# A vision tower block on one core: the first normalisation's upper channels written once and transposed by two 64-column products, low parts of the projection weights by column range, the last embedding tile in two column halves

## The chip, the cores and the metric

One NeuronCore of one Trainium2 chip. The metric is the device time of one execution in microseconds, median of the runs. TensorE (PE, with its weight loads, PEld), VectorE (DVE), ScalarE (ACT), GpSimd (POOL) and the DMA queues run side by side and are tied by semaphores alone.

## The reference, cut to what matters

16 images of 3 x 96 x 96 become 16 x 36 = 576 tokens of 192 channels; one block of a gated long-convolution layer and one of a mixture of experts follow.

```python
h = patches(x) @ W.T + b                                # 576 x 768 by 768 x 192
xn = (h - mean(h)) / sqrt(var(h) + 1e-5)                # first normalisation, over 192 channels
x_proj, z, v1, v2 = split(xn @ w_in + b_in, 4)          # 192 -> 768
y = conv(x_proj, filt) * v1 * v2 * silu(z)              # filt: 64 taps' basis @ w_filt, 36 tokens long
h = h + (y + depthwise3(xn)) @ w_out + b_out
xn2 = layernorm(h)
p, i = top2(softmax(xn2 @ router_w + router_b))
h = h + sum over the 2 experts: p * (gelu(xn2 @ w1[e] + b1[e]) @ w2[e] + b2[e])
```

## The kernel before, in words

**Tokens and channels.** The 576 tokens are five tiles `t` of 128, 128, 128, 128 and 64 rows (`TT`). Token-major tensors (`h_s`, `xn`) have tokens on the partitions. The products behind the normalisation need channels on the partitions, so each tile is transposed by TensorE against an identity (in the pack `pk128`, "pk" in the profile). The 192 channels are 128 (`DA`) and 64 (`DB`). The upper 64 stand twice, at partitions 0 to 63 and again at 64 to 127: `xn` is 256 wide, its last 128 columns hold channels 128 to 191 twice, and two transposes per tile write a bank of PSUM as 128 x 2 x 128.

**High and low parts.** Products of fp32 on the way to the end are made of fp32r products (in the profile of kernel instructions of type fp32r, one record each): x = `xth` + `xtl`, w = `win_h` + `win_l`, and `five()` (line 1054) adds five products: high x high, high x low and low x high for the lower 128 channels (w_h[:, 0], w_l), and two for the doubled upper ones. For these, `win_h[64:128, 1]` holds the low part of the upper weights, and `xth[:, 1]` and `xtl[:, 1]` the doubled channels, so that one product of 128 rows gives two terms. Embedding, transposes and filter spectrum are plain fp32; a plain fp32 product shows as two records of TensorE, each with its own weight load.

**Order.** Each engine's order is written out by hand in the program of its block; there is no scheduler. TensorE, from the start: 8 warm-up products, `embed(0)`, `embed(1)`, `embed(2)`, `transpose(0, 0)`, `embed(3)`, `transpose(0, 1)`, `embed(4)`, `transpose(0, 2)`, `filter_spectrum`, `project(0)`, `transpose(0, 3)`, `gate(0, 0)`, `gate(0, 1)`, `project(1)`, `transpose(0, 4)`, `forward(0)`, `gate(0, 2)`, `gate(0, 3)`, `forward(1)`, `gate(0, 4)`, and so on through the layer; from about 39 us the loop over the experts' 36 steps.

- `embed(t)` (line 1078): six products over 768 pixels, 192 moving columns, stationary 128 (tile 4: 64) columns, into bank t % 2.
- VectorE `embed(t)` (line 726) adds the bias to `h_s`, then `stats`: L714, L718, and for tiles 3 and 4 (`ROOTED`) L721 adds epsilon. Tiles 0 to 2 get their deviation from ScalarE (`deviation`, L527) and a reciprocal (L733), tiles 3 and 4 a power on POOL (L428). `normalise(t)` writes `xn` with L735 (channels 0 to 127) and L737 (128 to 191, twice).
- ScalarE's `cut_tile` (L542) copies a transposed tile from PSUM into `xth`, `keep` (L547) into `xt32`; VectorE's `cut` (L751) makes `xtl`. Further on `low_win_a` (L767) and `low_win_b` (L771) make the low parts of all 768 columns of the weights, each in one operation.
- `project(p)`: ten fp32r products for 2 x 72 tokens, columns 0 to 191 of the weights; it waits for `split[0]` (the `xtl` of its tokens) and `win_lo`. ScalarE L609 and VectorE `low_project` (L781) take its bank. `forward(p)` transforms it by three products; VectorE `spectrum(p)` (L789, two operations) multiplies by the filter's spectrum, and `forward(p + 1)` waits for that (`spec_mul`), since both use bank 5.
- `gate(h, m)`: for the half h of the tokens, 288 moving columns, five fp32r products each on the columns that `GATE_COL` gives (192 to 319, 320 to 447, 448 to 575, 576 to 703, 704 to 767); m = 4 has 64 columns. `inverse(h, k)` (L1153) has 72 moving columns, with k = 1 64 stationary ones, in plain fp32.
- POOL makes `fwd_l` (L472) and the low parts of `w1`, L402 and L404; both and VectorE's own pair L761 and L762 read and write SBUF alone.

## Time and profile before

| | |
|---|---|
| Median of 3 runs | 101.67 us (101.65 to 102.01) |
| The profiled execution's own time | 101.5 us |
| Its span, first to last instruction | 99.7 us |
| Granted TensorE clock, mean | 1.00 |
| Busy in the span: PE / PEld | 94.8 us (95%) / 88.3 us (89%) |
| DVE / ACT / POOL | 76.5 us (77%) / 61.9 us (62%) / 61.6 us (62%) |
| Chain that ended last, by engine | PE 80%, DVE 9%, DMA 5% |
| HBM read / written | 7.94 MB / 0.44 MB |

The profile shows one execution. Busy times are shares of the span; engines run side by side, so they add up to more than it. A record's duration on TensorE is longer than the distance to the next record, since products are pipelined: 128-column transposes last 0.27 us and start 0.11 us apart. The distance between starts is what a record costs. The times in the timelines count from the start of the span; the bracket behind a row tells idle time of the engine ahead of it and who ended that.

### The profile page before, as it was taken

How to read it: one execution, taken by the hardware profiler on the slowest of the kernel's cores; microseconds unless marked ns; L12 is line 12 of the kernel's file. 1: busy time of each engine (PE TensorE's matmuls, PEld its weight loads, DVE VectorE, ACT ScalarE, POOL GpSimd, SP SyncE). 2: the span in 40 equal slices, each digit the busy share in tenths (PEclk: the TensorE clock that was granted, in tenths of full speed). 3: DMA queues.
4: the chain of work that ended last, by engine and by line, in shares of the span. 5: the costliest groups of instructions: out<-in, count | busy, mean ns of one | idle time of the engine just before them, and what ended most of it. 6: DMA issues, size and time to landing. Idle time of an engine off the chain costs nothing.

```text
span 99.7 us, 2157 instructions
## 1 busy us (share of the span) xinstructions
PE 94.8 (95%) x714; PEld 88.3 (89%) x714; DVE 76.5 (77%) x220; ACT 61.9 (62%) x144; POOL 61.6 (62%) x92
## 2 busy tenths in 40 slices
PE   5989999999999999999999999999999999999980
PEld 1379986999999998888999999999998999999970
DVE  3007799989999947999897947999975678788890
ACT  0531499689897779696899955446546543676000
POOL 7925025485969889996968262297785368649000
PEclk9999999999999999999999999999999999999999
DMA  2999999993000000000000000000020000000003
GB/s 18 376 408 411 312 367 392 397 389 124 0 0 3 7 0 0 0 0 10 0 0 0 0 0 7 3 0 0 0 79 0 7 0 3 0 0 0 0 7 99
DMA packets 4275, 8.52 MB, mean 85 GB/s; under 512 B 506, under 2 KB 1960, under 8 KB 4264
## 3 DMA queue, kind: packets, MB, share of 16 engines
q1 hardware_dynamic: 3654, 7.48, 21.0%
q10 hardware_dynamic: 578, 0.89, 2.4%
q8 instruction: 6, 0.10, 0.4%
q14 instruction: 5, 0.04, 0.2%
q0 software_dynamic: 32, 0.02, 0.1%
HBM read 7.94 MB, written 0.44 MB: 84 GB/s over the span
## 4 chain that ended last, share of the span: by engine, by line
PE 80%; DVE 9%; DMA 5%; issue 1%; ACT 1%; ACTq 0%; DVEq 0%
PE bank L1054 36%; PE bank L1261 6%; PE bank L1153 5%; DMA tokw_s<-tokw 5%; PE bank L1268 5%; PE bank L1267 5%; PE bank L1266 5%; PE bank L1264 3%; PE bank L1171 2%; PE bank L1172 2%; DVE st L714 1%; PE bank L1273 1%; PE bank L1078 1%; DVE xtl L751 1%; DVE h_s L726 1%; PE bank L1272 1%
## 5 line engine op out<-in xcount | busy, mean ns | idle before, releaser
L661 ACT ACTIVATE x_s<-bank,pk 128x256 f32<-128x256 f32 (+1 forms) x36 | 17.9, 498 | 17.3 <-PE bank L1054 17.2
L503 POOL TENSOR_TENSOR gmhl<-x_s,gmhl 128x256 fp32r<-128x256 f32 (+1 forms) x36 | 19.1, 558 | 12.0 <-ACT gmhl L675 12.0
L933 DVE SCALAR_TENSOR_TENSOR h_both<-bank,gt,h_both 128x192 f32<-128x192 f32 (+2 forms) x47 | 21.1, 472 | 5.5 <-PE bank L1275 2.8
L1054 PE MATMUL bank<-xth,w_h 128*128 128x256 f32 (+1 forms) x72 | 21.9, 310 | 0.0
L1054 PE MATMUL bank<-xtl,w_h 128*128 128x256 f32 (+1 forms) x72 | 20.1, 295 | 0.0
L675 ACT ACTIVATE gmhl<-x_s 128x256 fp32r<-128x256 f32 (+1 forms) x36 | 15.6, 437 | 0.5 <-PE bank L1268 0.5
L1054 PEld LDWEIGHTS bank<-xth,w_h 128*128 128x128 f32 x72 | 13.6, 188 | 0.8 <-ACT x_s L661 0.4
L1054 PEld LDWEIGHTS bank<-xtl,w_h 128*128 128x128 f32 x72 | 13.5, 188 | 0.0
L1268 PE MATMUL bank<-w_hl,gmhl 128*128 128x192 f32 (+1 forms) x42 | 11.5, 273 | 0.0
L1267 PE MATMUL bank<-w_hl,gmhl 128*128 128x192 f32 (+1 forms) x42 | 11.4, 272 | 0.0
L1266 PE MATMUL bank<-w_hl,gmhl 128*128 128x192 f32 (+1 forms) x42 | 11.4, 272 | 0.0
L1078 PE MATMUL bank<-tokw_s,x_s 128*128 128x192 f32 (+1 forms) x60 | 10.6, 329 | 0.4 <-DMA tokw_s<-tokw 0.3
L1078 PEld LDWEIGHTS bank<-tokw_s,x_s 128*128 128x128 f32 (+1 forms) x60 | 9.3, 179 | 1.8 <-DMA x_s<-xt 0.8
L1054 PE MATMUL bank<-xth,w_l 128*128 128x256 f32 (+1 forms) x36 | 10.6, 294 | 0.0
L1261 PE MATMUL bank<-w_hl,gmhl 128*128 128x384 f32 x32 | 9.8, 357 | 0.0
L919 DVE TENSOR_TENSOR gmhl<-x_s,gmhl 128x256 fp32r<-128x256 f32 (+1 forms) x18 | 8.2, 474 | 1.7 <-ACT gmhl L675 1.7
L440 POOL TENSOR_TENSOR ex<-euler,dl 128x16 f32<-128x16 f32 (+1 forms) x2 | 7.1, 3551 | 2.5 <-DVE dl L859 2.5
L1264 PE MATMUL bank<-w_hl,gmhl 128*128 128x192 f32 x32 | 8.1, 252 | 0.0
L1268 PEld LDWEIGHTS bank<-w_hl,gmhl 128*128 128x128 f32 (+1 forms) x42 | 7.9, 189 | 0.0
L1267 PEld LDWEIGHTS bank<-w_hl,gmhl 128*128 128x128 f32 (+1 forms) x42 | 7.9, 189 | 0.0
L1266 PEld LDWEIGHTS bank<-w_hl,gmhl 128*128 128x128 f32 (+1 forms) x42 | 7.9, 189 | 0.0
L1054 PEld LDWEIGHTS bank<-xth,w_l 128*128 128x128 f32 x36 | 6.8, 190 | 0.0
(159 smaller groups left out, 245.8 us busy)
## 6 DMA issues: line engine op xcount, KB each, us to landing
stage<-w SPq DMA_DIRECT2D x6, 384.0 KB, 9.9
stage<-w SPq DMA_DIRECT2D x6, 288.0 KB, 12.2
x_s<-xt SPq DMA_DIRECT2D x3, 384.0 KB, 6.1
win_s<-win SPq DMA_DIRECT2D x1, 768.0 KB, 8.0
x_s<-xt SPq DMA_DIRECT2D x3, 192.0 KB, 4.4
tokw_s<-tokw ACTq DMA_DIRECT2D x1, 384.0 KB, 4.9
tokw_s<-tokw ACTq DMA_DIRECT2D x1, 288.0 KB, 3.8
out<-h_both SPq DMA_DIRECT2D x3, 96.0 KB, 1.7
```

Source lines behind the costliest of these rows:

```text
L503: last = g.tensor_tensor(gmhl[:, i % RING, dst], whole[:, src], gmhl[:, i % RING, src].bitcast(f32), ALU.subtract)
L661: nc.scalar.activation(ge[:, i % GE_RING, :w], bank[6 + i % 2][:, :w], ACT.Gelu, bias=par_s[:, P_B1 + j:P_B1 + j + 1]).then_inc(gelu_done, 1)
L675: nc.scalar.activation(gmhl[:, i % RING, :w], src, ACT.Copy).then_inc(gmh_done, 1)
L919: last = v.tensor_tensor(gmhl[:, i % RING, dst], whole[:, src], gmhl[:, i % RING, src].bitcast(f32), ALU.subtract)
L933: return v.scalar_tensor_tensor(acc, src, gt[:n, t, e:e + 1], acc, ALU.mult, ALU.add)
L1054: last = mm(dst, a, b, start=start and k == 0, stop=stop and k == len(terms) - 1)
L1078: last = mm(bank[t % 2][:n, :D], x_s[:, KP * s + k * n:KP * s + (k + 1) * n], tokw_s[:, k, :], start=k == 0, stop=k == KP - 1)
L1261: mm(b[:n, :2 * D], high, w2_hl[:, j, :, :], start=opens, stop=False)
L1264: last = mm(acc, low, w2_hl[:, j, 0, :], start=False, stop=ends)
L1266: mm(acc, high, w2_hl[:, j, 0, :], start=opens, stop=False)
L1267: mm(acc, high, w2_hl[:, j, 1, :], start=False, stop=False)
L1268: last = mm(acc, low, w2_hl[:, j, 0, :], start=False, stop=ends)
```

## The change

- `xn` is written once: `normalise` on VectorE makes one operation of 192 columns, where there were two; its semaphore counts one per tile. POOL's waits are adapted.
- TensorE's first transposes (`n == 0`): the lower 128 channels as before; the upper 64 are multiplied with the identity twice, as ordinary fp32 products of 64 stationary columns, once into partitions 0 to 63 and once into 64 to 127. The second normalisation (`n == 1`) keeps its two transposes.
- `low_win_a` and `low_win_b` work on three column ranges, `WIN_COLS` 0 to 191, 192 to 447, 448 to 767; the later ranges stand further down in VectorE's order, and the gates 0 and 2 wait for theirs.
- `embed(4)`: its six products go in turn to rows 0 to 63 and 64 to 127 of the bank, as two sums of three; VectorE adds both, in two operations with a wait on `h_half` between them.
- ScalarE: `cut_tile(0, 0)` and `keep(0)` ahead of `deviation(2)`.

```diff
--- before.py
+++ after.py
@@ -71,6 +71,7 @@
 CHUNKS = [(0, 1), (2, 3, 4)]
+WIN_COLS = (slice(0, 192), slice(192, 448), slice(448, 768))
 EPS = 1e-5
 
 W2_STEPS = {4: (2, 3), 7: (4,), 9: (5,)}
@@ -464,14 +465,14 @@
                             xp_h[BROW:XROWS].rearrange("p r q d -> p (r q) d").bitcast(f32), ALU.subtract).then_inc(bias_lo, 1)
             pool.wait_ge(bias_lo, 1)
             pool.wait_ge(ld_w1[0], 16)
-            pool.wait_ge(xn_ready[0], 6)
+            pool.wait_ge(xn_ready[0], 3)
             g.tensor_copy(w1_h[:, :, :W1P], piece1(0)).then_inc(w1_first, 1)
             pool.wait_ge(powers_set, 1)
             inverse_deviation(0, 3)
             pool.wait_ge(fwd_hi, 1)
             g.tensor_tensor(fwd_l[:, :], fwd_s, fwd_h[:, :].bitcast(f32), ALU.subtract).then_inc(fwd_lo, 1)
             inverse_deviation(0, 4)
-            pool.wait_ge(xn_ready[0], 2 * NT)
+            pool.wait_ge(xn_ready[0], NT)
             low_w1(0)
             short(0)
             short(1)
@@ -567,10 +568,10 @@
             deviation(1)
             act.wait_ge(ld_win, 16)
             cut_high(win_h[:, 0, :], win_s[:, 0, :], win_hi)
+            cut_tile(0, 0, tr_done, 2)
+            keep(0, 2)
             deviation(2)
             cut_high(win_h[:, 1, :], win_s[:, 1, :], win_hi)
-            cut_tile(0, 0, tr_done, 2)
-            keep(0, 2)
             cut_tile(0, 1, tr_done, 3)
             keep(1, 3)
             load_table(ACT.Silu)
@@ -723,7 +724,12 @@
             def embed(t):
                 rows = TT[t][1]
                 dve.wait_ge(tok_done, t + 1)
-                v.tensor_tensor(h_s[:rows, t, :], bank[t % 2][:rows, :D], tokb_s[:rows, :], ALU.add).then_inc(h_ready, 1)
+                op = v.tensor_tensor(h_s[:rows, t, :], bank[t % 2][:rows, :D], tokb_s[:rows, :], ALU.add)
+                if stacks(t):
+                    op.then_inc(h_half, 1)
+                    dve.wait_ge(h_half, 1)
+                    op = v.tensor_tensor(h_s[:rows, t, :], bank[t % 2][rows:2 * rows, :D], h_s[:rows, t, :], ALU.add)
+                op.then_inc(h_ready, 1)
                 stats(0, (t,), h_s)
 
             def normalise(t):
@@ -732,11 +738,8 @@
                     dve.wait_ge(sd_ready[0], t + 1)
                     v.reciprocal(rs[0][:rows, t:t + 1], sd[0][:rows, t:t + 1]).then_inc(rs_ready[0], 1)
                 dve.wait_ge(rs_ready[0], t + 1)
-                v.tensor_scalar(xn[:rows, t, :DA], h_s[:rows, t, :DA], mv[0][:rows, t, 0:1], rs[0][:rows, t:t + 1],
+                v.tensor_scalar(xn[:rows, t, :D], h_s[:rows, t, :], mv[0][:rows, t, 0:1], rs[0][:rows, t:t + 1],
                                 ALU.subtract, ALU.mult).then_inc(xn_ready[0], 1)
-                v.tensor_scalar(xn[:rows, t, DA:].rearrange("p (a d) -> p a d", a=2),
-                                h_s[:rows, t:t + 1, DA:].broadcast_to([rows, 2, DB]), mv[0][:rows, t, 0:1],
-                                rs[0][:rows, t:t + 1], ALU.subtract, ALU.mult).then_inc(xn_ready[0], 1)
 
             def cut(n, t):
 
@@ -762,13 +765,15 @@
                 v.tensor_tensor(w1_h[64:128, 1, c], piece1(q)[64:128, 1], w1_h[64:128, 1, c].bitcast(f32),
                                 ALU.subtract).then_inc(w1_lo[q], 1)
 
-            def low_win_a():
+            def low_win_a(k):
                 dve.wait_ge(win_hi, 1)
-                v.tensor_tensor(win_l[:, :], win_s[:, 0, :], win_h[:, 0, :].bitcast(f32), ALU.subtract).then_inc(win_lo, 1)
-
-            def low_win_b():
+                c = WIN_COLS[k]
+                v.tensor_tensor(win_l[:, c], win_s[:, 0, c], win_h[:, 0, c].bitcast(f32), ALU.subtract).then_inc(win_lo, 1)
+
+            def low_win_b(k):
                 dve.wait_ge(win_hi, 2)
-                v.tensor_tensor(win_h[64:128, 1, :], win_s[64:128, 1, :], win_h[64:128, 1, :].bitcast(f32),
+                c = WIN_COLS[k]
+                v.tensor_tensor(win_h[64:128, 1, c], win_s[64:128, 1, c], win_h[64:128, 1, c].bitcast(f32),
                                 ALU.subtract).then_inc(win_lo, 1)
 
             def low_project(p):
@@ -969,18 +974,22 @@
             embed(1)
             normalise(1)
             embed(2)
-            low_win_a()
+            low_win_a(0)
             normalise(2)
             embed(3)
-            low_win_b()
+            low_win_b(0)
             cut(0, 0)
             cut(0, 1)
             normalise(3)
+            low_win_a(1)
+            low_win_b(1)
             cut(0, 2)
             embed(4)
             low_project(0)
             cut(0, 3)
             normalise(4)
+            low_win_a(2)
+            low_win_b(2)
             first_gate_b(0)
             low_project(1)
             spectrum(0)
@@ -1075,14 +1084,16 @@
                     if t == 0 and k in FIRST:
                         pe.wait_ge(ld_x0[FIRST.index(k)], 16)
                         pe.wait_ge(ld_tokw[FIRST.index(k)], 16)
-                    last = mm(bank[t % 2][:n, :D], x_s[:, KP * s + k * n:KP * s + (k + 1) * n], tokw_s[:, k, :],
-                              start=k == 0, stop=k == KP - 1)
+                    parts = 2 if stacks(t) else 1
+                    row = n * (k % parts)
+                    last = mm(bank[t % 2][row:row + n, :D], x_s[:, KP * s + k * n:KP * s + (k + 1) * n], tokw_s[:, k, :],
+                              start=k < parts, stop=k >= KP - parts)
                 last.then_inc(tok_done, 1)
 
             def transpose(n, t, b, done):
 
                 rows = TT[t][1]
-                pe.wait_ge(xn_ready[n], 2 * t + 2)
+                pe.wait_ge(xn_ready[n], (n + 1) * (t + 1))
                 if n == 0 and t >= 2:
                     pe.wait_ge(xt_ready, t - 1)
                 if n == 1 and t == 0:
@@ -1095,7 +1106,12 @@
                     pe.wait_ge(split[1], t - 1)
                 dst = transposed(b, rows)
                 nc.tensor.transpose(dst[:, 0], xn[:rows, t, 0:DA], ident_s[:rows, :rows])
-                nc.tensor.transpose(dst[:, 1], xn[:rows, t, DA:], ident_s[:rows, :rows]).then_inc(done, 1)
+                if n == 0:
+                    for row in (0, DB):
+                        last = mm(dst[row:row + DB, 1], xn[:rows, t, DA:D], ident_s[:rows, :rows], start=True, stop=True)
+                else:
+                    last = nc.tensor.transpose(dst[:, 1], xn[:rows, t, DA:], ident_s[:rows, :rows])
+                last.then_inc(done, 1)
 
             def project(p):
 
@@ -1128,8 +1144,8 @@
                 i = 5 * h + m
                 if m == 0:
                     pe.wait_ge(split[0], tile_of((h + 1) * HALF - 1) + 1)
-                if i == 0:
-                    pe.wait_ge(win_lo, 2)
+                if i in (0, 2):
+                    pe.wait_ge(win_lo, 4 + i)
                 if i >= 2:
                     j = i - 2
                     if j % 5 == 0:
```

TensorE from the first transpose to the first projection, in the kernel before (L1097 and L1098 are the two transposes of a tile, L1078 `embed`, L1065 the filter spectrum):

```order
L1097 MATMUL bank<-pk,xn 128x128
L1098 MATMUL bank<-pk,xn 128x128
L1078 MATMUL bank<-tokw_s,x_s 128x192 x6
L1097 MATMUL bank<-pk,xn 128x128
L1098 MATMUL bank<-pk,xn 128x128
L1078 MATMUL bank<-tokw_s,x_s 64x192 x6
L1097 MATMUL bank<-pk,xn 128x128
L1098 MATMUL bank<-pk,xn 128x128
L1065 MATMUL bank<-pk 108x192 x2
```

The same stretch of the changed kernel, where the lines have moved: L1108 is the transpose, L1111 the 64-column products, L1089 `embed`, L1074 the filter spectrum.

```order
L1108 MATMUL bank<-pk,xn 128x128
L1111 MATMUL bank<-pk,xn 64x128 x2
L1089 MATMUL bank<-tokw_s,x_s 128x192 x6
L1108 MATMUL bank<-pk,xn 128x128
L1111 MATMUL bank<-pk,xn 64x128 x2
L1089 MATMUL bank<-tokw_s,x_s 64x192 x6
L1108 MATMUL bank<-pk,xn 128x128
L1111 MATMUL bank<-pk,xn 64x128 x2
L1074 MATMUL bank<-pk 108x192 x2
```

Each second transpose has become two products of 64 rows of output; `embed(4)` has as many products as before. Tiles 3 and 4 are changed alike, further on.

VectorE from the low parts `xtl` of tiles 0 and 1 to the first gate, in the kernel before (L767 and L771, the low parts of the weights, both stand ahead of it):

```order
L751 TENSOR_TENSOR xtl<-xt,xth 128x2x128 x2
L735 TENSOR_SCALAR xn<-h_s,mv,rs 128x128
L737 TENSOR_SCALAR xn<-h_s,mv,rs 128x128
L751 TENSOR_TENSOR xtl<-xt,xth 128x2x128
L726 TENSOR_TENSOR h_s<-bank,tokw_s 64x192
L714 BN_STATS st<-h_s 64x6
```
```order
L781 TENSOR_TENSOR xp_l<-bank,xp_h 72x384
L751 TENSOR_TENSOR xtl<-xt,xth 128x2x128
L735 TENSOR_SCALAR xn<-h_s,mv,rs 64x128
L737 TENSOR_SCALAR xn<-h_s,mv,rs 64x128
L798 SCALAR_TENSOR_TENSOR u_b<-bank,pk,zs_b 64x288
```

And in the changed kernel (L754 is `xtl`, L741 `xn`, L771 and L776 the weights' low parts, L727 and L731 the two adds of `embed`, L786 `low_project`, L803 the first gate):

```order
L754 TENSOR_TENSOR xtl<-xt,xth 128x2x128 x2
L741 TENSOR_SCALAR xn<-h_s,mv,rs 128x192
L771 TENSOR_TENSOR win_l<-win_s,win_h 128x256
L776 TENSOR_TENSOR win_h<-win_s,win_h 64x256
L754 TENSOR_TENSOR xtl<-xt,xth 128x2x128
L727 TENSOR_TENSOR h_s<-bank,tokw_s 64x192
L731 TENSOR_TENSOR h_s<-bank,h_s 64x192
L715 BN_STATS st<-h_s 64x6
```
```order
L786 TENSOR_TENSOR xp_l<-bank,xp_h 72x384
L754 TENSOR_TENSOR xtl<-xt,xth 128x2x128
L741 TENSOR_SCALAR xn<-h_s,mv,rs 64x192
L771 TENSOR_TENSOR win_l<-win_s,win_h 128x320
L776 TENSOR_TENSOR win_h<-win_s,win_h 64x320
L803 SCALAR_TENSOR_TENSOR u_b<-bank,pk,zs_b 64x288
```

Four pieces of 256 and 320 columns and the second add have moved in; one `xn` of each tile is gone. The pieces of 192 columns stand where the 768-column operations stood.

## Rows read from the trace of the kernel before

**Rows 1.** Windows: stretch, engines' busy us (instructions), granted clock, DMA share, GB/s.
```profile
17.00:37.00 20.00, 20.00 (x171) 19.12 (x172) 17.63 (x44) 16.86 (x38) 14.80 (x22) 1.00 0.33 123
37.00:99.00 62.00, 59.64 (x467) 57.65 (x465) 49.76 (x148) 36.91 (x91) 38.30 (x52) 1.00 0.03 9
```

**Rows 2.** Chain of waits, its last piece ahead of 17 us: start us, us, what.
```profile
16.18 0.77 DVE xtl L751 x2
```

**Rows 3.** Timeline of PE, 11 to 17 us: start us, us, instruction.
```profile
11.23 0.27 PE L1098 MATMUL bank<-pk,xn 128*128 128x128 f32 x1
11.34 2.12 PE L1078 MATMUL bank<-tokw_s,x_s 128*128 128x192 f32 x12
13.29 0.27 PE L1097 MATMUL bank<-pk,xn 128*128 128x128 f32 x1
13.40 0.27 PE L1098 MATMUL bank<-pk,xn 128*128 128x128 f32 x1
13.60 2.17 PE L1078 MATMUL bank<-tokw_s,x_s 128*64 128x192 f32 x12
15.70 0.33 PE L1097 MATMUL bank<-pk,xn 128*128 128x128 f32 x1
15.86 0.27 PE L1098 MATMUL bank<-pk,xn 128*128 128x128 f32 x1
15.97 0.81 PE L1065 MATMUL bank<-pk 65*108 65x192 f32 x4
17.00 0.31 PE L1054 MATMUL bank<-win_h,xth 128*72 128x192 f32 x1 [0.21 <-DVE xtl L751]
17.15 0.25 PE L1054 MATMUL bank<-win_l,xth 128*72 128x192 f32 x1
```

**Rows 4.** Timeline of DVE, 12 to 27 us.
```profile
12.46 0.93 DVE L767 TENSOR_TENSOR win_l<-win_s,win_h 128x768 fp32r<-128x768 f32 x1
...
15.20 0.96 DVE L771 TENSOR_TENSOR win_h<-win_s,win_h 64x768 fp32r<-64x768 f32 x1
...
16.86 0.34 DVE L735 TENSOR_SCALAR xn<-h_s,mv,rs 128x128 f32<-128x128 f32 x1
...
17.38 0.42 DVE L751 TENSOR_TENSOR xtl<-xt,xth 128x256 fp32r<-128x256 f32 x1
17.71 0.34 DVE L726 TENSOR_TENSOR h_s<-bank,tokw_s 64x192 f32<-64x192 f32 x1
...
21.12 0.56 DVE L781 TENSOR_TENSOR xp_l<-bank,xp_h 72x384 fp32r<-72x384 f32 x1 [0.35 <-ACT xp_h L609]
21.59 1.01 DVE L789 TENSOR_TENSOR x_s<-bank,spec_s 108x384 f32<-108x384 f32 x2
...
25.71 0.94 DVE L762 TENSOR_TENSOR w_h<-stage,w_h 64x384 fp32r<-64x384 f32 x1
```

**Rows 5.** Timeline of PE, 22 to 24 us.
```profile
22.70 0.39 PE L1122 MATMUL bank<-xp_h,fwd_h 97*108 97x384 f32 x1
...
23.27 0.30 PE L1054 MATMUL bank<-xth,win_h 128*64 128x288 f32 x1
23.41 0.29 PE L1054 MATMUL bank<-xth,win_l 128*64 128x288 f32 x1
```

**Rows 6.** Timeline of PE, behind 64-column products of L1153.
```profile
36.25 0.33 PE L1097 MATMUL bank<-pk,xn 128*128 128x128 f32 x1
36.42 0.27 PE L1098 MATMUL bank<-pk,xn 128*128 128x128 f32 x1
```

**Rows 7.** Timeline of PE, 27.6 to 28.3 us: 64-column products one after another.
```profile
27.35 1.15 PE L1153 MATMUL bank<-pk,x_s 108*64 108x72 f32 x15
```

**Rows 8.** Timeline of POOL.
```profile
15.31 1.28 POOL L428 TENSOR_TENSOR rs<-mv,minus_half 128x1 f32<-128x1 f32 x1 [0.22 <-DVE mv L721]
...
18.91 0.55 POOL L428 TENSOR_TENSOR rs<-mv,minus_half 64x1 f32<-64x1 f32 x1 [0.84 <-DVE mv L721]
20.29 1.01 POOL L402 TENSOR_TENSOR w_l<-stage,w_h 128x384 fp32r<-128x384 f32 x1 [0.83 <-DVE xn L737]
```

More of the change, by code:

```diff
@@ L239, in build @@
             sem, ["b2_blank", "sel_blank", "ghl_blank", "second_blank", "folded"])
-        eps_set, lg_set, spec_ev, h_ready, h2_ready, ones_set = map(
-            sem, ["eps_set", "lg_set", "spec_ev", "h_ready", "h2_ready", "ones_set"])
+        eps_set, lg_set, spec_ev, h_half, h_ready, h2_ready, ones_set = map(
+            sem, ["eps_set", "lg_set", "spec_ev", "h_half", "h_ready", "h2_ready", "ones_set"])
         xt_ready, nb_ready = sem("xt_ready"), sem("nb_ready")
```

## The prediction

> **What bounds the kernel now.** I read the windows first [rows 1]: from 17 to 37 us TensorE is busy 20.00 of 20.00 us, from 37 to 99 us 59.64 of 62.00, at the full granted clock (1.00, which is 2.4 GHz), while VectorE is busy 17.63 of the 20. So whatever delays TensorE after 17 us delays the end. Then the chain of waits [rows 2]: its last piece ahead of 17 us is VectorE's `xtl`, at 16.18 for 0.77 us, and the projection, which waits for that, follows at 17.00 [rows 3]; 80% of the whole chain is TensorE's. So VectorE decides when the first projection starts, and TensorE all that follows. Then TensorE's timeline just ahead: it hardly waits there either. Its last product of the filter spectrum (L1065: four records from 15.97, 0.163 us apart) lets the next start at 16.62; the projection starts at 17.00. **VectorE costs 0.38 us there, no more**, plus 0.06 us for a stream that starts anew (17.00 to 17.15, where later records are 0.09 apart). 0.44 us is all that a lighter VectorE can give back at this place unless TensorE's own work ahead of it shrinks. Last, VectorE's timeline [rows 4]: past 17 us it is nearly as full as TensorE, with 0.35 us idle before L781 at 21.12. `spectrum(0)` (L789, two operations from 21.59) ends at about 22.6 and `forward(1)`, which waits for it, starts at 22.70 [rows 5]: VectorE is close behind the bound there.
>
> The profiled execution took 101.5 us around a span of 99.7; the median of the runs is 101.67. I add the sum to both: the forecast lies between.
>
> **TensorE, before the projection.** Each record here is one of two that a plain fp32 product makes; a transpose makes one. What counts is from start to start.
>
> - Transposes. One costs 0.11 us (11.23 to 11.34). The second of each tile is replaced by two 64-column products with 128 moving columns: four records. A record of 192 columns takes 0.163 us (11.34 to 13.29 for twelve), so one of 128 takes 0.109. One after the other that is 0.44 us, +0.33 for each 128-row tile. If the first record of the lower half runs beside the second of the upper half, it is three times 0.109, +0.22.
> - The change between 128- and 64-column fp32 products. At 13.40 a transpose starts, and the 64-column product of `embed(4)` only at 13.60: 0.20 instead of 0.11. Its twelve records end at 15.70, 2.10 us for twelve at 0.163 (1.96). After them the transposes are 0.16 apart instead of 0.11 [rows 3]. Together 0.29 us for going in and out, **0.145 us each way**. The other place agrees: behind the 64-column products of L1153 the transposes again stand 0.17 apart, 36.25 to 36.42 [rows 6]. Products of fp32r with 64 columns don't pay it: 23.27 to 23.41, 0.14, with the 108-column products of `forward(1)` just ahead (22.70), and no gap [rows 5]. The new products are plain fp32, and transposes stand before them, so I charge it. The Trainium skill (TensorEngine Tiling (Array Packing), Tiling Modes) says that changing the tiling mode drains TensorE, while moving between tiles of one mode doesn't; by that rule, the trace agrees with it at 13.60 and 15.70 and not at 23.27.
> - So `transpose(0)` costs +0.22 and two changes, 0.29: +0.51. `transpose(1)` +0.22, since `embed(4)` follows it in 64 columns and the change that stood there only moves ahead. `transpose(2)` +0.51.
> - `embed(4)`: six products of two records, 12 x 0.163 = 1.96 us. They now alternate between rows 0 to 63 and 64 to 127 of the bank. If a product's first record runs beside the last one's second, that is seven steps, 1.14 us, -0.81; if nothing overlaps, 0. No row has two products in different column halves. The nearest, `embed(4)` itself, is the serial end. What speaks for the other end: 64 columns leave half of the array free, the halves share no output partition, and the weight loads aren't the limit, for 15 records of 64-column products with 72 moving columns take 1.15 us at L1153, some 0.06 apart [rows 7]. I take the overlap, as a choice and not as a row, and keep both ends. The Trainium skill (TensorE: Matmul & The Clock Gate, Packing small matmuls) has such column tiles run concurrently and gives 2.38x for three; no row here shows it.
>
> Sum: 0.51 + 0.22 - 0.81 + 0.51 = +0.43. TensorE is free at 16.62 + 0.43 = 17.05 and the projection starts there, without the anew-start's 0.06: **0 gained or lost** at this place. The 2 us that VectorE saves ahead of it can't be cashed.
>
> **TensorE, after it.** `transpose(3)` stands between fp32r products of 128: +0.51. `transpose(4)` has 64 moving columns: records at no less than the 0.06 of rows 7, three of them for one of 0.11 (+0.07), and one more change of shape (rows and columns both 64 instead of rows alone), 0.145: +0.22. Its way in and out I take as paid already, as it has 64 rows now too; if not, +0.29 more. **TensorE is 0.72 us later (0.05 - 0.06 + 0.51 + 0.22) from 21 us on.**
>
> **VectorE.** Ahead of the projection it loses 0.84 to 0.28 us for `win_l`, 0.98 to 0.28 for `win_h`, and one of two `xn` operations per tile. Low parts by a line through 256 elements at 0.33 (17.38) and 768 at 0.84 (12.46): 192 cost 0.28, 256 cost 0.34, 320 cost 0.40. An `xn` of 192 elements lies between the 0.26 of one of 128 and the 0.38 of L726; I take 0.30 for what took 0.52. But VectorE then waits: `tok_done` of `embed(3)` came at 13.46 and comes at 13.97, so L726 of tile 3 stays at 14.0, its variance at 15.1, and POOL's power for it ends near 16.59 [rows 8] as now. `xn(3)` starts at about 16.64 instead of 16.86. From there to `spectrum(0)`: -0.22 (start), +0.68 (the 256-column pieces), +0.38 (the second add of `embed(4)`, which also waits for the first; behind it stand `stats` and `low_project(0)`), +0.80 (the 320-column pieces), -0.44 (two `xn`), -0.35 (the idle time, now filled): **+0.85**. The last pieces run beside POOL's low pair (from 20.29) [rows 8], and beside POOL L762 took 0.97 us for 384 elements where the line says 0.46: up to +0.80 more, 1.65 in all. I stay near the lower end, +0.9, since L767 and the `xtl` rows, the most alike in form, are the uncontended ones. Since `forward(1)` has little slack to `spectrum(0)`, TensorE's lag becomes the larger of 0.72 and VectorE's. The gates' waits for the pieces cost nothing: `gate(0, 0)` would start at 18.65 and its pieces are there at about 17.7; `gate(0, 2)` at 22.1, its pieces at 21.3 to 22.1 (late only if both are contended).
>
> **ScalarE.** `cut_tile(0)` and `keep(0)` go ahead of `deviation(2)`: variance 2 comes 0.2 us earlier than now and the two copies (0.26 us each) follow the first `win_h` copy at once, so it starts within 0.1 us of now: 0. The table load and `cut_tile(2)` move back by the 0.5 us of `tr_done` 2, and VectorE comes to `cut(2)` later too (17.6 instead of 17.38): 0 to 0.1. POOL's copy of the first `w1` piece starts earlier, 0. No queue of transfers is touched.
>
> After `forward(1)` the bound is TensorE to the end [rows 1, 2], nothing is given back, and +0.9 us arrives: 101.5 + 0.9 = 102.4 by the profile, 102.57 by the median. **Forecast 102.5 us, slower by 0.8%**; its own range 102.2 to 103.3 (VectorE's two ends).
>
> **Rivals.**
> 1. *No overlap of column halves.* Each of four transposes costs 0.11 more, the last 0.06, `embed(4)` gives nothing (0.81): 0.72 + 1.31 = 2.03, **103.8 us**. For it: every row of the trace. Against it: nothing but the free half of the array.
> 2. *Faster: the halves run side by side in full and the change of shape is free here.* Then a pair of products takes the time of one: +0.11 for each of four transposes, nearly 0 for the last, and -0.98 for `embed(4)` (half of 1.96). The change of shape is charged seven times (two, none, two, two, one), so with a price d each TensorE's lag is 0.11 x 3 - 0.98 - 0.06 - 0.38 + 0.11 = -0.98 + 7d at most, cut to about -0.7 + 7d because VectorE has the second low part `xtl` only at 16.2; the point from which it decides is d = 0.1. It also needs POOL's power for tile 3, 1.28 us beside VectorE's long L771 but 0.55 us for tile 4 [rows 8], to fall to 0.55 beside the short piece: that takes 0.7 off VectorE's lag. With d = 0 and both, **101.0 us**. For: the fp32r rows pay nothing. Against: two places of plain fp32 show the price, and TensorE's rows start a product's two records one after the other.
> 3. *Full overlap, price paid.* TensorE's lag is -0.98 + 7 x 0.145 = +0.04, and VectorE's decides, 0.85 less what POOL's shorter power gives (up to 0.7): +0.2, **101.9 us**, no change that can be told.
>
> That the change doesn't do what it says is excluded: the order of instructions shows the products, the pieces and the split.
>
> **Chances.** Forecast 0.55, rival 1 0.20, rival 2 0.10, rival 3 0.15. About 0.5% (0.5 us) can be told from no change. Slower by more: 0.50 of the first, all of rival 1: 0.70; within: 0.05 of the first and 0.13 of rival 3: 0.18; faster: rival 2 and the rest of rival 3, 0.12. The range, 101.5 to 103.9, takes in all but the faster case.
>
> **What would show it.** The start of the first projection (17.0 by the forecast, 18.1 by rival 1, 16.2 by rival 2); the twelve records of `embed(4)` in 1.1 or 2.0 us; the distance from a transpose to the next product (0.20 for a change of shape); `forward(1)` at 23.4 to 23.7; VectorE idle ahead of `xn(3)`. The forecast is wrong if TensorE doesn't pay for the changes or if VectorE isn't close behind it at `forward(1)`.

## The result, and the profile after

The changed kernel takes **103.72 us** (median of 4 runs, 103.56 to 104.42) beside 101.84 us for the kernel before on the same chip: ratio **1.018, 95% interval 1.014 to 1.022**, slower. Each ratio here and below is taken against the kernel before on the same chip and leaves out slow, disturbed executions; the profiled ones of e6, e7 and e11 are such (1.1 to 1.9 us above their medians) and are read only up to `forward(1)`. The profiled execution took 103.57 us around a span of 101.8, 2.1 us more than the one before, at a granted clock of 0.996 (1.00 before): the clock is not where the time went.

Timeline of TensorE in the kernel after, 11 to 17 us; it answers to [rows 3]:

```profile
11.13 0.27 PE L1108 MATMUL bank<-pk,xn 128*128 128x128 f32 x1
11.34 0.44 PE L1111 MATMUL bank<-pk,xn 128*64 128x128 f32 x4
11.71 2.22 PE L1089 MATMUL bank<-tokw_s,x_s 128*128 128x192 f32 x12
13.76 0.27 PE L1108 MATMUL bank<-pk,xn 128*128 128x128 f32 x1
13.96 0.44 PE L1111 MATMUL bank<-pk,xn 128*64 128x128 f32 x4
14.23 1.15 PE L1089 MATMUL bank<-tokw_s,x_s 128*64 128x192 f32 x12
15.31 0.33 PE L1108 MATMUL bank<-pk,xn 128*128 128x128 f32 x1
15.57 0.44 PE L1111 MATMUL bank<-pk,xn 128*64 128x128 f32 x4
15.94 0.90 PE L1074 MATMUL bank<-pk 65*108 65x192 f32 x4
16.54 0.39 PE L1063 MATMUL bank<-win_h,xth 128*72 128x192 f32 x1
16.76 0.25 PE L1063 MATMUL bank<-win_l,xth 128*72 128x192 f32 x1
```

Two things are to be seen. The twelve records of `embed(4)` end after 1.15 us instead of 2.17, and the step takes 1.08 us from start to start (14.23 to 15.31). Six records of 0.163 are 0.98 and seven are 1.14. Taken bare, 1.08 lies between them, but the step also holds the change of shape behind it: twelve such records one after the other take 2.04 us in e9 below, 0.08 more than their 1.96. Six with that are 1.06; seven would be 1.22. So the halves run side by side in full. The transpose's pair says the same where the same shape follows: from 13.96 to 14.23 are 0.27 us, less than three records of 0.109 (0.33). And the change of shape is paid (11.13 to 11.34 is 0.21, not 0.11). So the projection starts at 16.54 instead of 17.00. Up to here the change **gains** 0.46 us, less 0.07 because the record behind the first follows after 0.22 instead of 0.15.

It is lost, and more, between 17 and 25 us. TensorE's waits of the kernel after, from 5 us to the end (us in total, times, longest):

```profile
PE bank L1138 <- DVE x_s L794: 0.5, 1, 0.5
PE bank L1063 <- DVE win_h L776: 0.4, 1, 0.4
PE bank L1063 <- DVE xp_l L786: 0.3, 1, 0.3
PE bank L1198 <- DVE xtl L754: 0.2, 1, 0.2
```

All three new ones are waits for VectorE. They lie at `project(1)`, `gate(0, 2)` and `forward(1)`; tile 4's transpose stands between:

```profile
19.99 0.28 PE L1063 MATMUL bank<-win_h,xth 128*72 128x192 f32 x1 [0.26 <-DVE xp_l L786]
...
21.05 0.27 PE L1108 MATMUL bank<-pk,xn 64*128 64x64 f32 x1
21.25 0.33 PE L1111 MATMUL bank<-pk,xn 64*64 64x64 f32 x4
21.52 0.42 PE L1138 MATMUL bank<-xp_h,fwd_h 97*108 97x384 f32 x1
...
22.67 0.40 PE L1063 MATMUL bank<-xth,win_h 128*128 128x288 f32 x1 [0.39 <-DVE win_h L776]
...
24.74 0.42 PE L1138 MATMUL bank<-xp_h,fwd_h 97*108 97x384 f32 x1 [0.47 <-DVE x_s L794]
```

The brackets tell less than what is lost, as a record's duration reaches past the point where the next could start. Starts tell it. Against the kernel before, the distance from the record ahead, and to the one behind, grew by 0.45 us at `project(1)`, 0.05 at tile 4's transpose, 0.65 at `gate(0, 2)` and 0.63 at `forward(1)`. That is 1.78 us behind VectorE. TensorE's own balance is small: 0.46 gained at the projection, 0.07 lost behind its first record, 0.46 lost at tile 3's transpose with the change back (17.57 to the second record of `gate(0, 0)` at 18.38; before, 17.95 to 18.30) and 0.20 at tile 4's, together +0.27.

`forward(1)` starts at 24.74; it was 22.70 [rows 5]. These 2.04 us arrive: the first product of the experts starts at 41.54 where it started at 39.48, and the span is 2.1 us longer. VectorE's timeline behind that, with POOL's under it, answers to [rows 4, 8]:

```profile
16.21 0.37 DVE L741 TENSOR_SCALAR xn<-h_s,mv,rs 128x192 f32<-128x192 f32 x1
16.50 0.42 DVE L771 TENSOR_TENSOR win_l<-win_s,win_h 128x256 fp32r<-128x256 f32 x1
16.95 0.42 DVE L776 TENSOR_TENSOR win_h<-win_s,win_h 64x256 fp32r<-64x256 f32 x1
17.41 0.43 DVE L754 TENSOR_TENSOR xtl<-xt,xth 128x256 fp32r<-128x256 f32 x1
17.75 0.34 DVE L727 TENSOR_TENSOR h_s<-bank,tokw_s 64x192 f32<-64x192 f32 x1
18.13 0.36 DVE L731 TENSOR_TENSOR h_s<-bank,h_s 64x192 f32<-64x192 f32 x1
...
19.29 0.55 DVE L786 TENSOR_TENSOR xp_l<-bank,xp_h 72x384 fp32r<-72x384 f32 x1
19.77 0.41 DVE L754 TENSOR_TENSOR xtl<-xt,xth 128x256 fp32r<-128x256 f32 x1
20.63 0.37 DVE L741 TENSOR_SCALAR xn<-h_s,mv,rs 64x192 f32<-64x192 f32 x1 [0.45 <-POOL rs L429]
20.92 0.48 DVE L771 TENSOR_TENSOR win_l<-win_s,win_h 128x320 fp32r<-128x320 f32 x1
21.43 1.19 DVE L776 TENSOR_TENSOR win_h<-win_s,win_h 64x320 fp32r<-64x320 f32 x1
22.65 0.52 DVE L803 SCALAR_TENSOR_TENSOR u_b<-bank,pk,zs_b 64x288 f32<-64x288 f32 x1
23.20 0.55 DVE L786 TENSOR_TENSOR xp_l<-bank,xp_h 72x384 fp32r<-72x384 f32 x1
23.68 1.01 DVE L794 TENSOR_TENSOR x_s<-bank,spec_s 108x384 f32<-108x384 f32 x2
```
```profile
15.26 0.68 POOL L429 TENSOR_TENSOR rs<-mv,minus_half 128x1 f32<-128x1 f32 x1 [0.47 <-DVE mv L722]
...
19.34 1.25 POOL L429 TENSOR_TENSOR rs<-mv,minus_half 64x1 f32<-64x1 f32 x1 [1.11 <-DVE mv L722]
21.08 1.19 POOL L403 TENSOR_TENSOR w_l<-stage,w_h 128x384 fp32r<-128x384 f32 x1 [0.48 <-DVE xn L741]
22.35 1.14 POOL L405 TENSOR_TENSOR w_h<-stage,w_h 64x384 fp32r<-64x384 f32 x1
```

VectorE is level with the kernel before when it adds tile 4 (17.75, was 17.71), late by 0.52 at `low_project(0)`, by 1.01 at `xn(4)`, and by 2.09 at `spectrum(0)` (23.68, was 21.59). The second jump holds an idle wait for POOL's power, which took 1.25 us instead of 0.55. The third holds the two pieces of 320 columns, 1.73 us from 20.92 to 22.65, of which the second took 1.19 us beside POOL's pair.

### The profile page after: what moved, and what is told of

It is laid out like the page before. It is cut to its first block, busy times and chain, and to the rows that moved or that the text cites. A ratio compares the mean times of both kernels' runs of the same rounds, so it can differ in the third digit from the quotient of the medians.

```text
span 101.8 us, 2188 instructions
## 1 busy us (share of the span) xinstructions
PE 96.4 (95%) x729; PEld 88.5 (87%) x729; DVE 77.0 (76%) x220; ACT 62.1 (61%) x144; POOL 61.2 (60%) x92
## 4 chain that ended last, share of the span: by engine, by line
PE 85%; DVE 4%; ACT 4%; issue 3%; POOL 2%; POOLq 0%
PE bank L1063 31%; PE bank L1089 9%; PE bank L1277 6%; PE bank L1169 5%; PE bank L1284 5%; PE bank L1283 5%; PE bank L1282 4%; PE bank L1069 4%; PE bank L1280 3%; PE bank L1187 2%; PE bank L1188 2%; PE bank L1289 1%; ACT L554 1%; POOL rs L429 1%; PE bank L1288 1%
## 5 line engine op out<-in xcount | busy, mean ns | idle before, releaser
L1089 PE MATMUL bank<-tokw_s,x_s 128*128 128x192 f32 (+1 forms) x60 | 10.0, 337 | 0.0
L1089 PEld LDWEIGHTS bank<-tokw_s,x_s 128*128 128x128 f32 (+1 forms) x60 | 8.9, 186 | 1.2 <-DMA x_s<-xt 0.8
```

What stands on the lines that cost most here:

```text
L1089: last = mm(bank[t % 2][row:row + n, :D], x_s[:, KP * s + k * n:KP * s + (k + 1) * n], tokw_s[:, k, :], start=k < parts, stop=k >= KP - parts)
```

## The experiments

Two theories. **VectorE's**: the end is set by the time at which VectorE finishes `spectrum(0)`; the loss is the second and third pieces, the second add, and POOL beside them. **TensorE's**: the added records and changes of shape set it. For each run the table gives the time, and when `forward(1)` starts against the kernel before, each counted from its own first `xn` (9.03 in the kernels before and after, 8.91 to 9.57 elsewhere, as the transfers ahead of it come), so that the start's own scatter is out.

| run | median us | ratio, 95% | so many us by ratio | `forward(1)` later by |
|---|---|---|---|---|
| after | 103.72 | 1.0181, 1.0139 to 1.0224 | 1.84 | 2.04 |
| e1 pieces whole | 102.27 | 1.0041, 1.0009 to 1.0074 | 0.42 | 0.59 |
| e2 POOL pair later | 104.93 | 1.0291, 1.0223 to 1.0358 | 2.96 | 1.33 |
| e3 split only | 102.48 | 1.0061, 1.0022 to 1.0100 | 0.62 | 0.77 |
| e4 products only | 102.89 | 1.0089, 1.0055 to 1.0123 | 0.91 | 1.22 |
| e5 pieces only | 102.98 | 1.0146, 1.0101 to 1.0192 | 1.49 | 1.14 |
| e6 tiles 3, 4 doubled | 104.09 | 1.0237, 1.0207 to 1.0268 | 2.41 | 2.48 |
| e7 pieces placed | 102.45 | 1.0052, 1.0029 to 1.0074 | 0.53 | 0.72 |
| e8 before, placed | 102.57 | 1.0069, 1.0045 to 1.0093 | 0.70 | 0.84 |
| e9 split undone | 103.80 | 1.0171, 1.0124 to 1.0218 | 1.75 | 1.71 |
| e10 before, upper pieces | 102.72 | 1.0057, 1.0032 to 1.0082 | 0.58 | 0.62 |
| e11 POOL pair waits | 103.59 | 1.0141, 1.0100 to 1.0181 | 1.44 | 1.33 |

In all but one run the two last columns agree within 0.4 us: what `forward(1)` loses is what the kernel loses. "From the same zero" below means counted so, with the first `xn` put at 9.03. The edits shown are cut to the lines that matter (`@@` stands for what is left out); the waits are adapted to them.

**e1: the low parts whole again, where they stood; the rest of the change kept.**

```diff
-WIN_COLS = (slice(0, 192), slice(192, 448), slice(448, 768))
+WIN_COLS = (slice(0, 768),)
@@
             normalise(3)
-            low_win_a(1)
-            low_win_b(1)
@@
             normalise(4)
-            low_win_a(2)
-            low_win_b(2)
```

> The changed kernel, but the low parts of the weights whole (768 columns) at the places that they have in the kernel before. Theory V (VectorE is late because 256- and 320-column pieces and the waits around them stand past the first projection): VectorE has both low parts xtl at about 16.8 us instead of 16.2, so the projection starts at 16.8, but low_project(0) is back near 18.9 (19.29 now), the first gate near 20.7 (22.65 now), and forward(1) starts at about 23.1 instead of 24.74: 102.1 us, 1.5 us below the changed kernel. Rival T (TensorE's products for the upper channels and their changes of shape are the price): these stay, and so does most of the 2 us: 103.2 us or more. Rival A (the second add of the last embedding tile delays VectorE): it stays too, 103 us or more.

1.0041, and TensorE has no bracketed wait between 15 and 27 us. The last pieces gone, VectorE's first gate starts at 21.18, having waited 0.32 for ScalarE. 1.4 of the 1.84 us go with the pieces, though TensorE's added work is all there and its projection even starts later (16.94 from the same zero). VectorE's theory holds for these. Up to 0.45 us of them may be POOL's power for tile 4, which takes 0.55 us here and not 1.25. The 0.59 us that `forward(1)` is still late are TensorE's added work behind the projection, 0.46 and 0.20 at tiles 3 and 4, less the 0.06 by which the projection is ahead of the kernel before.

**e2: POOL's pair behind its `short` steps.**

```diff
-            low_w1(0)
             short(0)
             short(1)
+            low_w1(0)
```

> The changed kernel with one move on POOL: its first pair of w1 low parts (L403, L405, from 21.08 us) stands behind the short convolution's additions. Theory C (VectorE's 320-column piece takes 1.19 us because POOL runs on SBUF beside it): the piece takes 0.45 to 0.5 us, the first gate and spectrum(0) come 0.7 us earlier, and so does forward(1): 102.9 to 103.1 us. If the piece is slow of itself (64 partitions, 320 columns), it keeps 1.19 us and the time stays at 103.6 us. If another wait takes over behind it, it falls to 0.5 us and the time falls by less than 0.3 us.

The contention is shown, and the remedy failed. VectorE in e2, then TensorE's longest waits:

```profile
21.30 0.49 DVE L776 TENSOR_TENSOR win_h<-win_s,win_h 64x320 fp32r<-64x320 f32 x1
```
```profile
PE bank L1108 <- ACT xn L601: 1.2, 1, 1.2
PE bank L1138 <- DVE x_s L794: 0.4, 1, 0.4
```

The same piece takes 0.49 us instead of 1.19, and `forward(1)` comes 0.7 us earlier than after. But POOL's own queue is late further on: two low pairs now stand ahead of the second normalisation's first power, which starts at 36.88 instead of 35.74, and TensorE waits 1.2 us for that normalisation's `xn`: in this run alone the two last columns part.

**e3: only the split of `embed(4)`, on the kernel before** (with VectorE's second add, not shown).

```diff
+                    parts = 2 if stacks(t) else 1
+                    row = n * (k % parts)
+                    last = mm(bank[t % 2][row:row + n, :D], ...
```

> The kernel before with the split of the last embedding tile alone. TensorE saves about 1.0 us ahead of the filter spectrum (15.64 instead of 16.62), but the projection still waits for VectorE's xtl, which ends at 16.94: it starts at 17.0 as before. The second add puts 0.38 us on VectorE ahead of low_project(0), and VectorE stood 0.1 us behind the bound at forward(1): +0.2 to +0.4 us, 101.9 to 102.1 us. A theory in which TensorE alone decides expects -0.4 us, 101.3.

TensorE frees about a microsecond ahead of the projection and spends it waiting there:

```profile
16.95 0.31 PE L1059 MATMUL bank<-win_h,xth 128*72 128x192 f32 x1 [1.19 <-DVE xtl L756]
```

What stays is VectorE's price, one more add and, here too, POOL's power in 1.25 us and `xn(4)` waiting 0.45 for it; TensorE then waits for `low_project(0)` and for `xn(4)`. Alone the split loses 0.6%, 0.6 us, where 0.2 to 0.4 us were expected and the long power was not.

**e4: only the transposes by two products, on the kernel before.**

```diff
+                if n == 0:
+                    for row in (0, DB):
+                        last = mm(dst[row:row + DB, 1], xn[:rows, t, DA:D], ident_s[:rows, :rows], start=True, stop=True)
```

> The kernel before with xn written once and the 64-column products alone (embed(4) whole, weights' low parts whole). TensorE: +0.36 us for each of tiles 0, 2, 3, some +0.1 for tile 1 and +0.25 for tile 4: the projection at 17.4 instead of 17.0, and 1.0 us of lag behind transpose(4). VectorE loses 0.2 us per tile and isn't late. 102.6 to 102.8 us. If the products' price on TensorE is hidden, 101.7.

Here TensorE does decide: it waits for nobody between 15 and 27 us, the projection starts at 17.59, `forward(1)` 1.22 us later than before, and VectorE idles (0.59, 0.58 and 0.36 us for ScalarE, which waits for TensorE). With the changes of shape around them the products cost TensorE 0.46 us at tiles 0 and 3, 0.44 at tile 2, 0.20 at tile 4 and 0.16 at tile 1, where `embed(4)` has 64 columns too (from start to start, against the kernel before, and at tile 2 against e5). VectorE's saving is worth nothing then.

**e5: only the pieces, on the kernel before** (the diff's parts on `WIN_COLS`, `low_win_a`, `low_win_b` and the gates).

> The kernel before with the low parts of the weights in three column ranges alone. Theory V: VectorE has xtl at about 15.9 us, TensorE is free at 16.62, so the projection starts 0.4 us earlier; but the four later pieces (0.34, 0.34, 0.40 us and one that takes up to 1.2 beside POOL) stand ahead of spectrum(0), which comes some 1.3 us later than before less the 0.35 us that was idle: forward(1) at 23.5 to 23.9 instead of 22.70, so +0.8 to +1.2 us: 102.5 to 103.0. Rival (the pieces only hurt together with the second add and the products): within 0.3 us of before.

1.0146, at least as dear as the products alone (the intervals overlap, and `forward(1)` is no later than in e4). The projection starts at 16.48, and yet `gate(0, 2)` and `forward(1)` wait for VectorE 0.33 and 0.48 us. VectorE's last piece, and POOL:

```profile
20.46 1.19 DVE L774 TENSOR_TENSOR win_h<-win_s,win_h 64x320 fp32r<-64x320 f32 x1
```
```profile
18.78 0.55 POOL L429 TENSOR_TENSOR rs<-mv,minus_half 64x1 f32<-64x1 f32 x1 [0.80 <-DVE mv L722]
20.11 1.19 POOL L403 TENSOR_TENSOR w_l<-stage,w_h 128x384 fp32r<-128x384 f32 x1 [0.79 <-DVE xn L738]
```

POOL's power is short here, and the long piece is there again.

**e6: the change, but `xn` of tiles 3 and 4 doubled and transposed as before.** It gives TensorE its old work for two tiles and VectorE one operation more for each.

```diff
-                if n == 0:
+                if n == 0 and t < 3:
```

> The changed kernel, but tiles 3 and 4 with xn written twice and transposed as before; tiles 0 to 2 with the products. TensorE gets back 0.35 us at tile 3 and about 0.25 us at tile 4, VectorE pays 0.2 us for each. Theory V: VectorE decides at forward(1), so the time is not better: 103.7 to 104.1 us. Rival T (TensorE's products behind the first projection are what the end sees): 103.1 us or less.

1.0237: not faster than after (1.0181; the intervals overlap), and `forward(1)` is 0.44 us later, though TensorE has less to do. By TensorE's theory it had to be faster.

**e7: the change with the pieces placed otherwise**: `win_l` whole behind `embed(2)`, and `win_h`'s pieces ahead of `embed(3)`, behind `normalise(3)` and ahead of `normalise(4)`, while VectorE would wait for POOL's power.

```diff
-                c = WIN_COLS[k]
+                c = slice(0, 4 * D)
@@
+            low_win_b(0)
             embed(3)
-            low_win_b(0)
@@
             normalise(3)
-            low_win_a(1)
             low_win_b(1)
@@
             cut(0, 3)
+            low_win_b(2)
             normalise(4)
-            low_win_a(2)
-            low_win_b(2)
```

> The changed kernel with the same low parts in other places on VectorE: the lower weights' part whole behind the third tile's statistics, where VectorE waits for ScalarE; the upper ones' first piece ahead of the fourth embed, the second behind normalise(3), the last ahead of normalise(4), where VectorE waits 0.45 us for POOL. Theory V: about 0.45 + 0.5 us of pieces are gone from the stretch and the last one is no longer beside POOL's pair (0.7 us): forward(1) comes 1.5 to 1.9 us earlier, 101.9 to 102.2 us. If TensorE's own lag decides then, it is +0.2 us against before, 101.9. Rival A (the second add and the slow power for tile 4 keep VectorE late): 102.6 us.

1.0052: 1.3 of the 1.84 us come back by moving the pieces and by joining `win_l`'s three into one, ahead of the projection; this run does not part the two. The last piece takes 0.49 us at 20.52, POOL's pair comes behind it, and no wait of TensorE is bracketed from 15 to 27 us. Yet the 0.72 us at `forward(1)` are not all TensorE's own. TensorE's timeline, and VectorE's:

```profile
19.88 0.29 PE L1061 MATMUL bank<-xtl,win_h 128*128 128x288 f32 x1
20.30 0.28 PE L1061 MATMUL bank<-win_h,xth 128*72 128x192 f32 x1
...
21.12 0.25 PE L1061 MATMUL bank<-win_h,xtl 128*72 128x192 f32 x1
21.47 0.27 PE L1106 MATMUL bank<-pk,xn 64*128 64x64 f32 x1
```
```profile
19.60 0.55 DVE L786 TENSOR_TENSOR xp_l<-bank,xp_h 72x384 fp32r<-72x384 f32 x1
...
21.04 0.37 DVE L741 TENSOR_SCALAR xn<-h_s,mv,rs 64x192 f32<-64x192 f32 x1
```

`project(1)` comes 0.42 us behind the record ahead, where 0.13 would do, and 0.15 behind the end of `low_project(0)`, just as in after, where the bracket names it. Tile 4's transpose comes 0.35 behind its record (before: 0.18), right behind `xn(4)`. Together that is 0.46 us for VectorE, and TensorE's own share is again some 0.27. That is the run's rival A in part: the second add and the long power (1.25 us here too) keep VectorE late, and the time, 102.45, is nearer to its 102.6 than to the 101.9 to 102.2 expected.

**e8: the same placement on the kernel before**, with neither products nor split.

> The kernel before with these placed pieces alone (no products, no split). VectorE has the second xtl at about 16.3 us, so the projection starts at TensorE's 16.62 instead of 17.0 (-0.4 us); 0.95 us of pieces stand behind it, 0.35 us of which fill idle time, and tile 4's add isn't doubled. Theory V: forward(1) 0 to 0.3 us earlier than before, 101.4 to 101.7 us. If the slow power for tile 4 shows here too (1.25 us for 0.55), 102.0 to 102.3 us.

1.0069, slower than both cases of the expectation. The projection starts 0.5 us earlier than before from the same zero (16.44 in its own), and nothing is left of it: `gate(0, 0)` waits 0.42 us for `xtl`, POOL's power for tile 4 takes 1.16 us, `xn(4)` is at 20.63 (before: 19.62), and its transpose waits 0.31 us for it. The last piece stands between that power's end (20.49) and `xn(4)`.

**e9: the change without the split** (and so without VectorE's second add, not shown).

```diff
-                    parts = 2 if stacks(t) else 1
-                    row = n * (k % parts)
+                    last = mm(bank[t % 2][:n, :D], ...
```

> The changed kernel with the last embedding tile whole again (six products one after the other, one add). TensorE pays about 1.1 us more ahead of the first projection, which starts near 17.6 us instead of 16.54; VectorE is rid of the second add (0.38 us) and perhaps of the slow power for tile 4 (0.55 us instead of 1.25), ahead of low_project(0) and the gates. Theory V: the end follows VectorE, so the time does not grow although TensorE has 1.1 us more: 103.0 to 103.7 us, with forward(1) at 24.2 to 24.7 us. A theory in which TensorE's work ahead of the projection counts expects 104.5 us or more.

TensorE has a microsecond more, the projection starts at 17.49 from the same zero (after: 16.54), and the time is that of after (1.0171; `forward(1)` 0.33 us earlier). The timeline of TensorE:

```profile
14.69 2.11 PE L1082 MATMUL bank<-tokw_s,x_s 128*64 128x192 f32 x12
16.73 0.33 PE L1101 MATMUL bank<-pk,xn 128*128 128x128 f32 x1
```

The same twelve records without the alternation take 2.04 us from start to start, 1.08 with it. It is the two halves that overlap. The microsecond that they save is worth nothing in the changed kernel, where the split also costs VectorE its second add (0.38 us); POOL's power for tile 4, 1.25 us in after, takes 0.55 here.

**e10: the kernel before with only `win_h` in three pieces, and POOL's pair behind the third.**

```diff
+            pool.wait_ge(win_lo, 4)
             low_w1(0)
@@
             normalise(3)
+            low_win_b(1)
@@
             normalise(4)
+            low_win_b(2)
```

> The kernel before with only the upper weights' low part in three pieces (192 columns at the old place, 256 behind normalise(3), 320 behind normalise(4)) and POOL's first w1 pair waiting for the last of them. VectorE has the second xtl 0.6 us earlier, so the projection starts near TensorE's 16.62 instead of 17.0; 0.45 us stands behind xn(3), and the last piece (0.48 us if POOL stands still) fills the idle 0.35 us ahead of low_project(1). Theory V: forward(1) 0.1 to 0.3 us earlier than before, 101.4 to 101.7 us with before at 101.8. If the power for tile 4 meets VectorE's work on SBUF and takes 1.2 us, it is 0.3 us slower than before.

The attempt to keep what the pieces give and avoid what they cost. 1.0057: 0.6 us slower, where 0.1 to 0.3 faster was expected, or 0.3 slower with the long power. VectorE and POOL:

```profile
20.19 0.34 DVE L737 TENSOR_SCALAR xn<-h_s,mv,rs 64x128 f32<-64x128 f32 x1 [0.45 <-POOL rs L429]
...
20.82 0.49 DVE L775 TENSOR_TENSOR win_h<-win_s,win_h 64x320 fp32r<-64x320 f32 x1
```
```profile
19.00 1.16 POOL L429 TENSOR_TENSOR rs<-mv,minus_half 64x1 f32<-64x1 f32 x1 [0.84 <-DVE mv L723]
```

The piece is short, and the long power takes 0.45 us back.

**e11: the change with POOL's pair held until the sixth piece.**

```diff
+            pool.wait_ge(win_lo, 6)
             low_w1(0)
             short(0)
```

> The changed kernel, but POOL's first w1 pair waits until VectorE has written the sixth piece of low parts; nothing else is moved. Theory C (the last piece takes 1.19 us because POOL reads and writes SBUF beside it): it takes 0.49 us as in the run with the pair moved behind the additions, forward(1) comes 0.7 us earlier, and POOL's later work is late by 0.2 to 0.5 us, where it has waited for ScalarE before: 102.9 to 103.2 us. If POOL's lateness comes back at the second normalisation as it did with the pair moved, 103.5 us or more.

The piece takes 0.49 us at 21.50, the first gate starts at 22.02 instead of 22.65, and `forward(1)` comes 0.7 us earlier. The ratio, 1.0141, is lower than after's, but the intervals overlap, so that gain is not shown in time, only in the trace.

No version beat the kernel before.

## Why the prediction was right or wrong

The direction, and the place where it is settled, were right: VectorE's lag, and not TensorE's, arrives at `forward(1)` and stays. The time was 1.2 us too low: 103.72 lies outside the forecast's own range of 102.2 to 103.3, and only the range that took in the rivals holds it. The nearest time, rival 1's 103.8, stood on a mechanism that didn't happen. Point by point:

1. **Change of shape, 0.145 us each way**: held. Tile 0's transpose and `embed(3)` behind it take 2.63 us (11.13 to 13.76) where they took 2.17, +0.46. The pair of products itself is 0.16 of that (0.27 between records of the same shape, for 0.11), which leaves 0.15 for each of two changes. Some 0.1 of a change shows in the first records behind the pair, not in the distance ahead. The tile of 64 rows cost +0.20 us (0.47 from start to start, 21.05 to 21.52, where two transposes took 0.27); the forecast had 0.22.
2. **Overlap of the column halves**: forecast as staggered by one record; it is full. `transpose(0)` cost +0.46 instead of +0.51, `transpose(1)` and `embed(4)` together -0.86 instead of -0.59, `transpose(2)` with the filter spectrum +0.44 instead of +0.51. And TensorE was free earlier than 16.62: where nothing holds the projection it starts 0.79 us behind `transpose(2)`'s start (e5: 15.69 to 16.48; e10: 15.81 to 16.60), so 16.49 in the kernel before. So the projection's start, forecast at 17.05, came at 16.54, which is the overlap of rival 3. TensorE's lag behind tile 4's transpose was 0.76 us (`forward(0)` at 21.52, was 20.76) where 0.72 was forecast, but by luck: 0.27 was its own, and 0.5 was lost behind VectorE. This step of the sum missed.
3. **VectorE's lag, +0.9 "near the lower end"**: the step that failed; it measured 2.09 at `spectrum(0)`, above even the contended end of 1.65. Against the terms: start of `xn(3)` -0.65 instead of -0.22 (POOL's power for it took 0.68 us beside the shorter piece instead of the 1.28 kept in the sum, and the idle time that the prediction named as its sign is not there: `xn(3)` follows `xtl` at once); the 256-column pieces +0.91 instead of +0.68 (0.45 and 0.46 from start to start); the second add +0.38 as forecast; the 320-column pieces +1.73 instead of +0.80; POOL's power for tile 4 +0.5, forecast at nothing; gaps at `low_project(0)` +0.1; the two `xn` -0.57 instead of -0.44; idle time filled -0.32 instead of -0.35.
4. Of the +1.73, 0.70 us is contention with POOL's pair (1.19 against 0.49 in e2, e7, e10 and e11), shown by taking the overlap away. Another 0.23 is that the two pieces cost 0.51 and 0.52 us from start to start even alone, where the line through other operations said 0.40; so did the 256-column ones, 0.45 for 0.34. The prediction named the contention, priced it at up to 0.80, and then stayed at the other end because L767 is more alike in form. The row that bore on it was the one beside POOL [rows 4], not the one of like form: what ran at the same time mattered more than the shape.
5. **POOL's power for tile 4 in 0.55 us**: wrong in the kernel after (1.25), and no step had it. It made VectorE's idle wait of 0.45 us ahead of `xn(4)` and put the last pieces later.
6. **"The gates' waits for the pieces cost nothing"**: `gate(0, 0)` held. `gate(0, 2)` waited 0.39 us by its bracket, with its piece ready at 22.62, by the contention of one piece alone where the text said both.
7. **ScalarE, 0 to 0.1**: nothing in the waits speaks against it; no run isolates it.

Rival 1 is refuted by e9 beside after, rival 2 by the price of the shape. Rival 3 was right in mechanism, full overlap with VectorE deciding, and its time, 101.9, too low by VectorE's terms.

## What to carry to other kernels

Splitting an operation and moving its tail later isn't free because the work is the same: the tail lands beside other work, so look up what runs there on the other engines, and price it by the row that ran under that condition. Where the low parts stand, and in how many pieces, made 1.3 us of difference (e7) with the same arithmetic. A saving on the engine that bounds the kernel counts only up to its next wait: the split saves TensorE a microsecond, and e3 and e9 show it worth nothing with what it costs VectorE. And an engine that shows no wait in brackets may still be held: compare the distance between starts with that of the kernel before, as in e7.

## What the runs showed of the hardware

- **VectorE behind POOL.** A `win_h` piece of 64 x 320 takes 0.49 us alone and 1.18 or 1.19 beside POOL's first subtraction, in four kernels (after, e5, e6, e9). In after, POOL's runs from 21.08 to 22.27, and the piece, issued at 21.43, ends at 22.62, 0.35 us later, less than the 0.49 that it takes alone: it did next to nothing until POOL was nearly done. The Trainium skill (SBUF — State Buffer, SBUF: two separate sides) calls the port pair that VectorE and GpSimd share an exclusive lock, not a split of bandwidth, and names a VectorE operation with two inputs in SBUF against a GpSimd operation that reads SBUF; by that rule, the trace agrees, and it is what priced 4 above. It agrees less well the other way round: POOL's subtraction was issued while the lower piece ran (20.92 to 21.40), which would hold it for 0.32 us, and it grew by 0.18 only (1.19 for 1.01).
- **POOL's power is 0.55 or about 1.2 us for the same 64 values.** In the long ones (after, e2, e3, e6, e7, e8, e10, e11: 1.16 to 1.25) VectorE's `xtl`, also two inputs from SBUF, runs inside it, and in all eight the power ends 0.41 or 0.42 us behind the end of `xtl` (in after 20.59 behind 20.18); tile 3's power of 1.28 us in the kernel before ends 0.43 behind L771. But `xtl` follows the power's start as closely in kernels where it took 0.55 (19.11 behind 18.78 in e5, 20.16 behind 19.73 in e1). What decides between them stays open; taking `xtl` away from its side wasn't tried.
- **Halves overlap with plain fp32 too.** Each product of two records beside its neighbour in the other 64 columns: 12 records in 1.08 us against 2.04 (e9), of which six steps of 0.163 are 0.98. The Trainium skill (TensorE: Matmul & The Clock Gate, Part 3: Packing small matmuls) has matmuls in distinct column groups run at once; the trace agrees, here with a factor of 1.9 for two halves.
